# Graph attention plus routed experts: weights laid out by the host, the first split moved to VectorE, and the residual added on TensorE

**Profiler page.** The page is one execution under the profiler, slowest core; times in us unless marked ns, Lnnn a source line. Parts: engine busy times, 40 slices in busy tenths (PEclk is TensorE's granted clock), DMA queues, the critical chain, the costliest instruction groups (busy, mean ns, idle before and its releaser), DMA issues.

```text
span 760.6 us, 28623 instructions
## 1 busy us (share of the span) xinstructions
PE 672.7 (88%) x7125; PEld 586.0 (77%) x7126; DVE 589.6 (78%) x1838; ACT 566.5 (74%) x1539; POOL 569.1 (75%) x711
## 2 busy tenths in 40 slices
PE   3499899899998998999898894599999999999995
PEld 2377777777777777777676773499999999999994
DVE  1489999999999999999999994366666666666663
ACT  3378888888888888888888773377777777777772
POOL 4655878878788787878878646278878788788786
PEclk9999999999999999999999996699999999999998
DMA  2876756465574655646465651245555555555553
GB/s 52 203 180 169 207 138 166 129 155 151 133 178 125 149 141 147 164 124 168 128 146 154 168 150 54 63 65 73 69 66 69 70 68 71 63 69 69 63 70 39
DMA packets 105676, 88.76 MB, mean 117 GB/s; under 512 B 12440, under 2 KB 90912, under 8 KB 105632
## 3 DMA queue, kind: packets, MB, share of 16 engines
q1 hardware_dynamic: 80960, 68.95, 35.9%
q0 software_dynamic: 24096, 19.03, 19.0%
q10 hardware_dynamic: 576, 0.27, 0.1%
HBM read 51.87 MB, written 36.32 MB: 116 GB/s over the span
## 4 chain that ended last, share of the span: by engine, by line
PE 47%; issue 14%; DVE 13%; DMA 10%; POOL 9%; SPq 3%; DVEq 1%; ACT 1%; POOLq 0%; ACTq 0%
PE psS L1150 8%; PE psT L1150 8%; PE psR L1162 7%; PE psQ L1162 7%; DMA kp<-qk_parts 5%; DVE pT L834 4%; PE psO L1023 3%; PE psQ L1057 3%; DMA qk_parts<-parts 3%; PE psS L999 3%; DVE nmax L795 3%; PE psT L1008 2%; SPq L470 2%; POOL routed_rows L579 2%; DMA out<-yw,xr 1%
## 5 line engine op out<-in xcount | busy, mean ns | idle before, releaser
L631 POOL DMA_INDIRECT out<-yw,xr x136 | 211.4, 1554 | 66.5 <-issue 30.0
L651 ACT ACTIVATE ex<-psS,nmax 128x256 f32<-128x256 f32 x512 | 215.4, 476 | 54.2 <-DVE nmax L795 48.6
L795 DVE TENSOR_REDUCE nmax<-psS 128x2 f32<-128x512 f32 x256 | 174.1, 680 | 34.9 <-PE psS L999 34.1
L579 POOL DMA_INDIRECT routed_rows<-rows,posi x128 | 127.1, 993 | 61.5 <-issue 27.9
L834 DVE SCALAR_TENSOR_TENSOR pT<-adj_in,psT 128x512 f32<-128x512 f32 x256 | 171.4, 670 | 0.6 <-PE psT L1008 0.6
L1008 PE MATMUL psT<-ident,ex 128*128 128x128 f32 x1024 | 156.2, 275 | 0.0
L961 DVE TENSOR_SCALAR hT<-psT,b1T 128x128 f32<-128x128 f32 x272 | 83.0, 347 | 83.0 <-PE psT L1150 80.8
L1008 PEld LDWEIGHTS psT<-ident,ex 128*128 128x128 f32 x1024 | 121.0, 142 | 5.1 <-DVE pT L834 0.9
L999 PE MATMUL psS<-kp,qp 96*128 96x256 bf16 x512 | 99.7, 276 | 22.1 <-DMA kp<-qk_parts 18.7
L1023 PE MATMUL psO<-pT,vaug 128*32 128x128 f32 x2048 | 82.6, 279 | 25.7 <-DVE pT L834 25.1
L735 ACT ACTIVATE hT<-psS,b1T 128x128 f32<-128x128 f32 x272 | 83.7, 358 | 8.9 <-issue 5.5
(11 more groups left out here) (157 smaller groups left out, 1121.4 us busy)
## 6 DMA issues: line engine op xcount, KB each, us to landing
qk_parts<-parts SPq DMA_DIRECT2D x32, 384.0 KB, 2.7
xr<-routed_rows SPq DMA_DIRECT2D x136, 65.0 KB, 2.0
adj_in<-in_adj_t SPq DMA_DIRECT2D x32, 256.0 KB, 3.4
qp<-qk_parts SPq DMA_DIRECT2D x32, 192.0 KB
kp<-qk_parts SPq DMA_DIRECT2D x32, 192.0 KB
xin<-in_x SPq DMA_DIRECT2D x32, 128.0 KB, 3.5
qp<-qk_parts SPq DMA_DIRECT2D x32, 128.0 KB
kp<-qk_parts SPq DMA_DIRECT2D x32, 128.0 KB
```

Of the source, the lines that this page charges most:

```text
L579: g.indirect_dma_start(xs, bass.IndirectOffsetOnAxis(ap=posi[:, q, k:k + 1], axis=0), rows[:, q, c, s, :], None).then_inc(s_sc[q], DMA)
L631: g.indirect_dma_start(out, bass.IndirectOffsetOnAxis(ap=xr[:, v, D:D + 1].bitcast(U32), axis=0), yw[:, v, :], None, compute_op=ALU.add).t ...
L651: ins = s.activation(ex[:, m % 2, j * N:(j + 1) * N], psS[:, m % 2, j * N:(j + 1) * N], ACT.Exp, bias=nmax[:, m % 4, j:j + 1])
L795: v.tensor_reduce(nmax[:, (m + 2) % 4, :], psS[:, m % 2, :].rearrange("p (j k) -> p j k", j=2), AX.X, ALU.max, negate=True).then_inc(s_max, 1)
```

**Starting point.**

| | us |
|---|---|
| median of 3 runs (lowest, highest) | 763.81 (763.69, 763.90) |
| the profiled execution, its span | 762.36, 760.6 |
| busy over the span: PE, DVE | 672.7, 589.6 |
| busy over the span: ACT, POOL | 566.5, 569.1 |
| a body of the batch pipeline in the steady part | 13.35 |
| first scores of batch 1 after their pack landed | at 40.9 |

**Task.**

```
x: 32 batches x 256 nodes x 128 channels; 8 heads of 16; 8 experts of 128 -> 512 -> 128, top 2
x = x + attention(layernorm(x), adj)
    q, k, v = xn @ Wq.T, xn @ Wk.T, xn @ Wv.T
    scores  = q k^T / 4 + log(adj + 1e-6);  attn = softmax(scores)
    out     = (attn v) @ Wo.T + bo
x = x + moe(layernorm(x))
    gate = x @ Wg.T + bg; the two best experts, their softmax weights
    out  = sum over the two of weight * (relu(x @ W1[e].T + b1[e]) @ W2[e].T + b2[e])
```

**Modification.** The host lays the five small weight matrices out as they are used, so their transposes and the copies behind them go; one load brings the four projections, and the gate's and biases follow a body later. VectorE makes the split of batch 0 in place of GpSimd, and ScalarE's queue issues the three loads of batch 0's packed keys. The layernorm statistics are taken one body earlier (batch b+4, steps 5 and 7), and GpSimd computes 1/std at the start of its body, ahead of the scatter. The product `possel` moves from step 7 to step 0 of the next body. TensorE adds x1 to the projected attention by a product with the identity in the same accumulation, and ScalarE copies the sum to x1 in step 5; VectorE's addition is gone.

```diff
 SyncE
-for k, w in enumerate((Wq, Wk, Wv, Wo)):
-    sp.dma_start(w_raw[:, k, :], w).then_inc(s_w, DMA)
-sp.dma_start(wg_raw[:, :], Wg).then_inc(s_w, DMA)
+sp.dma_start(wT[:, :, :], Wt.rearrange("p (k o) -> p k o", k=4)).then_inc(s_w, DMA)
 ...
+if isinstance(b, int) and b == -3:
+    gate_and_bias()
 ...
 for dst, at in ((qp, 0), (kp, 2 * PARTS - n)):
+    if isinstance(b, int) and b == -2 and dst is kp:
+        continue
 GpSimd
+if has(b, 3, NB):        # from behind the scatter to ahead of it
+    ge_apart(pool, s_ln, b + 4)
 ...
-if has(b, 2, NB):
+if has(b, 2, NB) and has(b, 1, NB):
+    if isinstance(b, int) and b == -1:
+        pool.wait_ge(s_parts, 1)
     pool.wait_ge(s_qk, b + 3)
     link.count(g.tensor_tensor(halves(rest), halves(qk), part_of(q, 0), ALU.subtract))
 ScalarE
+if m == 5 and has(b, -1, NB):
+    ge_apart(act, s_y, b)
+    s.activation(x1[:, tile_span((b - 1) * NC, NC)], psR[:, N:2 * N], ACT.Copy).then_inc(s_res, 1)
 ...
+if m == 5 and isinstance(b, int) and b == -1:
+    act.wait_ge(s_store[0], DMA)
 ...
+        act.dma_start(kp[row:row + n * HD, 0],
+                      src[at * HD:(at + n) * HD]).then_inc(s_pack[0], DMA)
 VectorE
+def split_first():
+    dve.wait_ge(s_qk, 1)
+    link.count(v.tensor_tensor(halves(rest), halves(qk), part_of(0, 0), ALU.subtract))
+    link(v.tensor_tensor(part_of(0, 1), halves(qk), part_of(0, 0), ALU.subtract))
+    v.tensor_tensor(part_of(0, 2), halves(rest), part_of(0, 1), ALU.subtract).then_inc(s_parts, 1)
 ...
 if m == 6 and tail:
-    ge_apart(dve, s_y, b)
-    ge(dve, s_xb, b)
-    mine = x1[:, tile_span((b - 1) * NC, NC)]
-    v.tensor_tensor(mine, psR[:, N:2 * N], mine, ALU.add).then_inc(s_res, 1)
     ge_apart(dve, s_res, b)
 ...
-if m == 1 and front:
+if m == 5 and front:     # bn_stats, now of xin of batch b+4
 ...
-if m == 3 and front:
+if m == 7 and front:     # bn_aggr
 TensorE
-for k in range(4):
-    t_.transpose(psS[:, 0, k * P:(k + 1) * P], w_raw[:, k, :], ident[:, :])
-t_.transpose(psX[:, 0:E], wg_raw[:, :], ident[0:E, 0:E]).then_inc(s_wt, 1)
 ...
-ins = t_.matmul(y, onT[:, c * P:(c + 1) * P], wT[:, 3, :], start=True, stop=True)
+t_.matmul(y, onT[:, c * P:(c + 1) * P], wT[:, 3, :], start=True, stop=False)
+ins = t_.matmul(y, ident[:, :], x1[:, tile_span((b - 1) * NC + c, 1)],
+                start=False, stop=True)
```

More of the change, by code:

```diff
@@ L112, in __call__, with adj_moe_kernel @@
         return (self.word >> (3 * (u + off + 1))) & 7
-def adj_moe_kernel(nc, x, adj_t, Wq, Wk, Wv, Wo, bo, Wg, bg, W1t, b1t, W2t, b2, out):
+def adj_moe_kernel(nc, x, adj_t, Wt, bo, Wgt, bg, W1t, b1t, W2t, b2, out):
     NB, N, D = x.shape
@@ L168, in adj_moe_kernel @@
         iota_e = sb("iota_e", [P, E])
-        w_raw = sb("w_raw", [P, 4, P])
         wT = sb("wT", [P, 4, P])
-        wg_raw = sb("wg_raw", [E, D])
         wgT = sb("wgT", [P, E])
@@ L271, in adj_moe_kernel @@
         s_b = sem("s_b")
-        s_wt = sem("s_wt")
+        s_wb = sem("s_wb")
         s_wts = sem("s_wts")
@@ L433, in small_weights, with gate_and_bias @@
             def small_weights():
-                for k, w in enumerate((Wq, Wk, Wv, Wo)):
-                    sp.dma_start(w_raw[:, k, :], w).then_inc(s_w, DMA)
-                sp.dma_start(wg_raw[:, :], Wg).then_inc(s_w, DMA)
-                sp.dma_start(bo_bc[:, :], bo.unsqueeze(0).broadcast_to([P, D])).then_inc(s_w, DMA)
-                sp.dma_start(bg_bc[:, :], bg.unsqueeze(0).broadcast_to([P, E])).then_inc(s_w, DMA)
+                sp.dma_start(wT[:, :, :], Wt.rearrange("p (k o) -> p k o", k=4)).then_inc(s_w, DMA)
+            def gate_and_bias():
+                sp.dma_start(wgT[:, :], Wgt).then_inc(s_wb, DMA)
+                sp.dma_start(bo_bc[:, :], bo.unsqueeze(0).broadcast_to([P, D])).then_inc(s_wb, DMA)
+                sp.dma_start(bg_bc[:, :], bg.unsqueeze(0).broadcast_to([P, E])).then_inc(s_wb, DMA)
             def body(b, i, par):
@@ L568, in body @@
             def body(b, i, par):
+                if has(b, 3, NB):
+                    _, q = use(i, par, 3)
+                    ge_apart(pool, s_ln, b + 4)
+                    link(g.tensor_scalar(var_e[:, :], mv[:, q, :, 1], LN_EPS, None, ALU.add))
+                    link(g.tensor_tensor(rstd[:, q, :], var_e[:, :], neg_half[:, :], ALU.pow))
+                    link(g.tensor_tensor(shift[:, q, :], mv[:, q, :, 0], rstd[:, q, :], ALU.mult))
+                    g.tensor_tensor(shift[:, q, :], shift[:, q, :], minus1[:, :], ALU.mult).then_inc(s_rstd, 1)
                 if has(b, -3, NB):
@@ L602, in body @@
                     if isinstance(b, int) and b == -3:
-                        pool.wait_ge(s_w, DMA * 7)
+                        pool.wait_ge(s_wb, DMA * 3)
                     pool.wait_ge(s_xin[q], DMA * (h + 1))
@@ L699, in body @@
                         ins.then_inc(s_xn, 1)
+                    if m == 5 and isinstance(b, int) and b == -1:
+                        act.wait_ge(s_store[0], DMA)
+                        row = 0
+                        for n in PRODUCTS:
+                            src = parts_dram[0].rearrange("s (d h) t -> (s d) h t", h=HEADS)
+                            at = 2 * PARTS - n
+                            act.dma_start(kp[row:row + n * HD, 0],
+                                          src[at * HD:(at + n) * HD]).then_inc(s_pack[0], DMA)
+                            row += n * HD
                     if m == 6 and has(b, -2, NB):
@@ L756, in _ @@
             link = Chain(dve, s_dc, s_waited)
-            def by_depth(k):
-                return wT[:, k, :].rearrange("p (d h) -> p h d", h=HEADS), \
-                    psS[:, 0, k * P:(k + 1) * P].rearrange("p (h d) -> p h d", h=HEADS)
             def small_weights():
[L764 to L770, removed]
+                dve.wait_ge(s_w, DMA)
+                v.tensor_scalar(wT[:, 0, :], wT[:, 0, :], float(HD) ** -0.5, None, ALU.mult).then_inc(s_wts, 1)
+            def split_first():
[3 more added lines that the diff above has]
+                v.tensor_tensor(part_of(0, 2), halves(rest), part_of(0, 1), ALU.subtract).then_inc(s_parts, 1)
+            dve.wait_ge(s_const, 1)
+            v.tensor_copy(psX[:, N:N + E], iota_e[:, :]).then_inc(s_wts, 1)
             def gate_bias():
@@ L786, in body @@
                 for m in range(GR):
-                    end, last, tail, front = has(b, -3, NB), has(b, -2, NB), has(b, -1, NB), has(b, 3, NB)
+                    end, last, tail, front = has(b, -3, NB), has(b, -2, NB), has(b, -1, NB), has(b, 4, NB)
                     _, qe = use(i, par, -3)
                     _, q2 = use(i, par, -2)
-                    h3, q3 = use(i, par, 3)
+                    h4, q4 = use(i, par, 4)
                     G = b * GR + m
@@ L801, in body @@
                                                    egap[:, :].unsqueeze(2), ALU.mult))
+                        dve.wait_ge(s_rin, b - 2)
+                        link.count(v.tensor_tensor(possel[:, :, :, :], onehot[:, :, :, :],
+                                                   posn[:, qe, 0:NC, :].unsqueeze(2).broadcast_to([P, NC, SLOTS, E]),
+                                                   ALU.mult))
                     if m == 2 and tail:
@@ L845, in body @@
                                             AX.X, ALU.add).then_inc(s_pos, 1)
-                    if m == 1 and front:
-                        ge_apart(dve, s_ln, b + 3)
-                        ge_apart(dve, s_xin[q3], DMA * (h3 + 1))
+                    if m == 5 and front:
+                        ge_apart(dve, s_ln, b + 4)
+                        ge_apart(dve, s_xin[q4], DMA * (h4 + 1))
                         for c in range(NC):
-                            link.count(v.bn_stats(stats[:, c, :], xin[:, q3, c * D:(c + 1) * D]))
+                            link.count(v.bn_stats(stats[:, c, :], xin[:, q4, c * D:(c + 1) * D]))
                     if m == 2 and tail:
@@ L855, in body @@
                                         rec[:, :].unsqueeze(2).broadcast_to([P, 16, HD]), ALU.mult).then_inc(s_on, 1)
-                    if m == 3 and front:
+                    if m == 7 and front:
                         link.after_apart()
+                        ge_apart(dve, s_rstd, b + 3)
                         for c in range(NC):
-                            ins = v.bn_aggr(mv[:, q3, c, :], stats[:, c, :])
+                            ins = v.bn_aggr(mv[:, q4, c, :], stats[:, c, :])
                             if c < NC - 1:
@@ L884, in body @@
                     if m == 7 and last:
[L885 to L888, removed]
                         dve.wait_ge(s_gexp, b - 1)
@@ L892, in body @@
                         small_weights()
+                    if isinstance(b, int) and b == -2 and m == GR - 1:
+                        split_first()
                     if isinstance(b, int) and b == MID + 1 and m == GR - 1:
@@ L898, in body @@
                         dve.wait_ge(s_late, 1)
+                        dve.wait_ge(s_wb, DMA * 3)
```

(21 more changed lines are left out.)

**After the run.** The kernel now needs 3.2% more time.

The changed kernel takes 787.35 us (median of 4 runs, 786.33 to 789.21); the kernel before took 763.75 in the same rounds. The ratio is 1.0319, with a 95% interval of 1.0288 to 1.0351: slower by 3.2%.

A forecast was written before the change was run, and what follows sets the result against it. VectorE was taken to set the batch pace, with the packed keys just as tight; the pace would pass to TensorE or both. 763.8 - 7 (batch half) - 4 (start) = 752.8 us, range 745 to 761.

The forecast's parts named there:

- 4 us at the start: Kernel start: projections about 2 us earlier, GpSimd's batch 1 split some 5 us earlier, bounded by batch 0's steps; 4 us saved.
- 7 us in the batch half: Batch pipeline: of 0.43 us taken from VectorE per body, 0.25 stays, over some 28 bodies; 7 us saved.
- nothing in the expert half: Expert half: claimed to stay as it is, with no gain or loss.
- the free gain of the early layernorm: Batch bodies: powers ahead of the scatter let split, store and pack go about a microsecond earlier; no cost counted.
- the packed keys' limit: Batch pipeline's second loop: keys land just as TensorE wants them, as GpSimd splits q and k behind scatter and powers.
- the 0.25 of the forecast: Batch body: share in us expected to stay of the 0.43 us addition taken from VectorE.
- The rival that was named: Batch steps 5 and 6: new VectorE waits add 0.3 us a body and eat the start's gain; about 769 us, slower 0.11.

**Why the prediction was wrong.**

The forecast was 752.8 us, from 4 us at the start, 7 us in the batch half and nothing in the expert half. The measured 787.35 us is slower than before, and one step turned the sign.

**The main cause: the expert half did not stay as it is.** The forecast put it at zero because the diff doesn't touch it. But the change takes 8 instructions out of VectorE's program ahead of the expert loop, and with that the loop of 333 instructions begins two instructions ahead of a border between blocks of loaded instructions. It then touches four blocks instead of three, and at each of the four branches back VectorE stands still for 2.8 to 3.2 and then for 2.2 to 2.6 us, with a load of instructions in each gap: 45 instruction loads in that queue instead of 25. Four turns of the loop took 214.8 us instead of 185.9. With two idle instructions put ahead of the loop and nothing else changed, the four turns took 186.0 us and the kernel 760.14; with one, it took 787.93. The kernel before, with 120 idle instructions put there and nothing of the change in it, took 796.64. The cause is therefore the place of the loop in VectorE's code, and none of the work that the change moves. Putting the residual back on VectorE adds 20 instructions ahead of the loop, and that kernel had no gaps either (767.61 us): it was by its count of instructions that the change did harm.

The Trainium skill, "Runtime: NRT & Kernel Launch", section "Instruction fetch mechanics", says that an engine loads its instructions ahead in sequence through a queue of its own, and that a branch taken to a target outside of the few loaded blocks has to wait for a load. The trace agrees, with 3.16 us behind the branch and 2.19 us at the next border. The same section gives blocks of 16 KiB, two at a time; here the rows of that queue show 0.37 MB in 45 loads, 8.2 KB each, 120 instructions more put the gaps where 8 fewer do, and 125 to 129 instructions lie between two loads within a turn, so for VectorE the measurement stands, at 128 instructions a block.

**The start: right in its sum, its parts too small.** 4 us were forecast from loading the weights ready for use and from moving batch 0's split to VectorE. The first multiplication by the adjacency came at 26.4 us instead of 30.4, 4.0 us earlier. Of the parts, GpSimd's split of batch 1 came 7.1 us earlier where some 5 were forecast, and the first scores of batch 1 came at 35.65 us instead of 40.91, 5.3 earlier; at the last multiplication 3.7 us were left. That batch 0's own steps would leave 4 was a guess that came out; no run isolates them.

**The batch half: the engines' work right, the 7 us wrong.** The forecast took the residual's addition of 0.43 us off VectorE, gave TensorE two products of 0.22 us each, and expected 0.25 us a body to stay. The products took 0.22 us each, and the work shifted as forecast. But from the first multiplication by the adjacency to the last it is 427.2 us instead of 426.9: the 7 us are nothing, and VectorE's waits for the scores of TensorE went from 8.6 to 17.1 us in the 300 us from 100 to 400. The step that failed here, as far as the runs show it, is the free gain of the early layernorm: the earlier statistics and powers were taken to lift the packed keys' limit and to cost nothing. The keys were in time, for the waits from 100 to 400 us list none for them, where there were 5.6 us. But with the residual alone put back on VectorE and all else as changed, the batch half took 435.9 us: 9.0 more than in the kernel before, and 8.3 more than in the changed kernel with two idle instructions (427.6).

So on top of the rest of the change the residual on TensorE gives 0.26 us a body, and the rest costs 0.28. That the 0.26 is so near to the 0.25 of the forecast is in part luck, as it goes with a loss that the forecast didn't have: with the layernorm put back to its old places and the residual left on TensorE, the batch half took 426.1 us, only 0.8 less than before. There bodies ran at 13.07 us for a while, but TensorE waited 10.5 us for the keys from 100 to 400 us, and from 240 us on the chain is GpSimd's alone, with 13.45 us from one split to the next. The forecast had GpSimd only as the source of the keys; moving its powers ahead of the scatter brings the split forward but leaves its body as long. It had treated the limits as if one move could lift them together; as the traces read, the change lifts one and brings others nearer. That the statistics cost because VectorE is waited for in steps 5 to 7 is a reading of the traces; no run separates them from the other moves (`possel` in step 0 of the next body), and that cause stays open.

**The rival that was named missed as well.** It was a time of 769 us from new waits of VectorE in step 6, for TensorE's longer sum and ScalarE's copy, and in step 5, for an input just loaded, at 0.3 us a body. In the changed kernel none of VectorE's waits from 100 to 400 us is for the copy, and those for the input are 0.9 us in all, three times; the batch half is as long as before. The input's load does stand on the chain seven times in these 300 us, so that much of the rival is there, but not its price, and the slowdown comes from elsewhere.

The parts add up: in the profiled executions the first branch back comes 3.5 us earlier, the four turns take 28.9 us longer, and 25.4 us is the difference of the spans.

**What to carry to other kernels.**

A change that adds or removes instructions ahead of a loop moves the loop in that engine's code, also where it does nothing to the loop: when a part that the diff doesn't touch gets slower, look for idle time with no releaser right behind the branch back, and count the instruction loads. Two idle instructions then tell more than any rearrangement, and a padding that puts the top of the loop onto a border may be worth more than the change (here 27 us). And where several limits are within a few tenths of a us of each other, a move that relieves one has to be priced on the others.

**What the runs showed of the hardware that was not expected.**

- A loop of 333 instructions on VectorE ran without reloading when it touched three blocks of 128 instructions, and reloaded in every turn when it touched four: 20 loads more in four turns, five a turn. The tops tried lie 0 to 18 instructions behind a border (no gaps) and 1 or 2 ahead of one (gaps); the places between were not run. Five is four blocks and one beyond; that the block loaded ahead at the loop's end pushes out the one at its top is a reading of this number, not something that a run isolates.
- The step is one instruction wide: with one idle instruction ahead of the loop the changed kernel took 787.93 us, with two 760.14 us.
- Gaps of 5.1 to 5.6 us on VectorE cost 7.2 us a turn; behind the first of them TensorE, left idle, came back at a granted clock of 0.50 for 4.6 us and took 2.06 us for eight products that otherwise took 0.89.
